# Adding expert outputs to the tokens' rows inside the scatter, one scatter at a time

### Which function is being tuned?

```python
x = x + attn_a(layernorm(x))      # 16 heads, blocks of 64 positions
x = x + ffn(layernorm(x))
x = x + attn_b(layernorm(x))      # toroidal bias, output projection
x = x + ffn(layernorm(x))

def ffn(x):
    flat_x = x.reshape(-1, C)                       # 4096 x 128
    top_vals, top_idx = top_k(flat_x @ Wr, 2)       # 8 experts, 2 a token
    rw = softmax(top_vals)
    combine = sum(rw[..., None] * one_hot(top_idx, 8), axis=1)
    g = einsum('nc,ech->neh', flat_x, Wg)           # hidden 512
    u = einsum('nc,ech->neh', flat_x, Wu)
    eo = einsum('neh,ehc->nec', silu(g) * u, Wd) / sqrt(12)
    return einsum('ne,nec->nc', combine, eo)
```

### What does the change do?

The scatter adds its rows onto the tokens' rows in HBM (`compute_op=ALU.add`): in the first expert stage onto `kept`, where the first attention has stored the residual rows, in the second onto `out`, where the second attention now stores its rows, one store for each tile of 128 tokens. A token's two experts now write the same row, so each scatter waits until the one before has landed. Rows of padding have places outside the 4096 tokens and are left out by the bounds check. The second attention reads `kept` alone; the loads of `expert_out`, `join` and the closing stage are gone.

```diff
 # constants
-    c[:, C_TOKEN:C_TAIL] = 2 * (np.arange(TILES) * P + p[:, None])
-    c[:, C_TAIL:C_HEAD] = 2 * (TOKENS + np.arange(EXPERTS + SPARE) * P + p[:, None])
+    c[:, C_TOKEN:C_OUT] = np.arange(TILES) * P + p[:, None]
+    c[:, C_OUT:C_TAIL] = p[:, None] % ROWS * POSITIONS + p[:, None] // ROWS * TILES + np.arange(TILES)
+    c[:, C_TAIL:C_HEAD] = TOKENS + np.arange(EXPERTS + SPARE) * P + p[:, None]
 # second_layer, SyncE
-            def fetch_outs(c):
-                if c >= 2:
-                    sp.wait_ge(joined, c - 1)
-                sp.dma_start(outs[c % 2][:, :, :].rearrange("p t c -> p (t c)"), crossed(d.outputs, c, BATCH))\
-                    .then_inc(outs_loaded[c % 2], 16)
-
             for c in range(QUADS):
-                sp.dma_start(kept[:, c, :, :].rearrange("p t c -> p (t c)"), crossed(d.kept, c, BATCH))\
-                    .then_inc(kept_loaded[c], 16)
-                fetch_outs(c)
+                sp.dma_start(kept[:, c, :, :].rearrange("p t c -> p (t c)"), crossed(d.kept, c, BATCH)).then_inc(loaded[c], 16)
+            for c in range(QUADS):
+                sp.wait_ge(summed, c + 1)
+                for t in range(BATCH):
+                    sp.dma_start(crossed(d.out, c, BATCH)[:, :, t * D:(t + 1) * D], k.stream[:, c * BATCH + t, 0:D]).then_inc(based, 16)
...
+            sp.wait_ge(based, 16 * TILES)
 # second_layer, VectorE
-            def join(c):
-
-                dve.wait_ge(kept_loaded[c], 16)
-                dve.wait_ge(outs_loaded[c % 2], 16 * (c // 2 + 1))
-                tile = k.stream[:, c * BATCH:(c + 1) * BATCH, 0:D]
-                nc.vector.tensor_tensor(tile, kept[:, c, :, :], outs[c % 2][:, :, 0:D], ALU.add).then_inc(half_joined, 1)
-                dve.wait_ge(half_joined, c + 1)
-                nc.vector.tensor_tensor(tile, tile, outs[c % 2][:, :, D:2 * D], ALU.add).then_inc(joined, 1)
...
-                dve.wait_ge(joined, c + 1)
+                dve.wait_ge(loaded[c], 16)
...
 # experts
+    total = (d.kept, d.out)[layer]
...
                 out_ready.wait(pool, n)
+                if 1 <= s < 3:
+                    pool.wait_ge(stored[1 - u], 16)
+                elif s >= 3:
+                    pool.wait_ge(stored[1 - u], (n + u) * 8)
                 settle(k, pool)
-                pool.indirect_dma_start(d.expert[:, :], bass.IndirectOffsetOnAxis(ap=place[s % 4][:, 0:1], axis=0),
-                                        out[u][:, :], None).then_inc(stored[u], 16)
+                pool.indirect_dma_start(total[:, :], bass.IndirectOffsetOnAxis(ap=place[s % 4][:, 0:1], axis=0),
+                                        out[u][:, :], None, bounds_check=TOKENS - 1, oob_is_err=False,
+                                        compute_op=ALU.add).then_inc(stored[u], 16)
...
-                nc.vector.scalar_tensor_tensor(place[v][:, :], rows[v][:, D + 1:D + 2], k.step_expert[:, bass.ds(n, 1)],
-                                               rows[v][:, D:D + 1], ALU.not_equal, ALU.add).then_inc(placed.sem, 1)
+                nc.vector.tensor_copy(place[v][:, :], rows[v][:, D:D + 1]).then_inc(placed.sem, 1)
 # build
-        stages = [(setup,), (first_layer,), (experts, 0), (second_layer,), (experts, 1), (combine,)]
+        stages = [(setup,), (first_layer,), (experts, 0), (second_layer,), (experts, 1)]
```

More of the change, by code:

```diff
@@ L52 @@
 REGION_ROWS = EXPERTS * REGION + SPARE * P
-C_IDENT, C_UPPER, C_BIAS, C_EYE, C_EXPERT, C_BASE, C_STEP, C_ROOT, C_TOKEN, C_TAIL, C_HEAD, C_END = (int(x) for x in np.cumsum(
-    [0, P, P, 32, 32, EXPERTS, EXPERTS, STEPS, 1, TILES, EXPERTS + SPARE, 4]))
+C_IDENT, C_UPPER, C_BIAS, C_EYE, C_EXPERT, C_BASE, C_STEP, C_ROOT, C_TOKEN, C_OUT, C_TAIL, C_HEAD, C_AFTER, C_END = (int(x) for x in np.cumsum(
+    [0, P, P, 32, 32, EXPERTS, EXPERTS, STEPS, 1, TILES, TILES, EXPERTS + SPARE, 4, STEPS]))
 ROW = D + 6
@@ L75, in constants @@
     c[:, C_ROOT] = -0.5
-    c[:, C_TOKEN:C_TAIL] = 2 * (np.arange(TILES) * P + p[:, None])
-    c[:, C_TAIL:C_HEAD] = 2 * (TOKENS + np.arange(EXPERTS + SPARE) * P + p[:, None])
-    c[:, C_HEAD:C_END] = (p[:, None] % 32) // HD == np.arange(4)
+    c[:, C_TOKEN:C_OUT] = np.arange(TILES) * P + p[:, None]
+    c[:, C_OUT:C_TAIL] = p[:, None] % ROWS * POSITIONS + p[:, None] // ROWS * TILES + np.arange(TILES)
+    c[:, C_TAIL:C_HEAD] = TOKENS + np.arange(EXPERTS + SPARE) * P + p[:, None]
+    c[:, C_HEAD:C_AFTER] = (p[:, None] % 32) // HD == np.arange(4)
+    c[:, C_AFTER:C_END] = 16 * ((np.arange(STEPS) + 1) // 2 - 1)
     return c
@@ L250, in _ @@
             nc.vector.tensor_copy(k.eye[:, :], k.const[:, C_EYE:C_EXPERT])
-            nc.vector.tensor_copy(k.stream[:, :, D], k.const[:, C_TOKEN:C_TAIL])
+            nc.vector.tensor_copy(k.stream[:, :, D], k.const[:, C_TOKEN:C_OUT])
             nc.vector.tensor_copy(k.tails[:, :, D], k.const[:, C_TAIL:C_TAIL + EXPERTS])
@@ L255, in _ @@
             nc.vector.tensor_copy(k.wqk[0][:, 1, :], raw[:, 1, :])
-            nc.vector.tensor_scalar(k.kbias[0][:, :], k.const[:, C_HEAD:C_END], cols[:, 1:2], None, ALU.mult)
+            nc.vector.tensor_scalar(k.kbias[0][:, :], k.const[:, C_HEAD:C_AFTER], cols[:, 1:2], None, ALU.mult)
             nc.vector.tensor_scalar(k.region[:, :], k.const[:, C_BASE:C_STEP], 1.0 / P, None, ALU.mult)
@@ L265, in _ @@
             nc.vector.tensor_copy(spread[:, :], bias[:, :].to_broadcast([P, P])).then_inc(bias_spread, 1)
-            nc.vector.tensor_scalar(k.kbias[1][:, :], k.const[:, C_HEAD:C_END], k.cols[:, 3:4], None, ALU.mult)
+            nc.vector.tensor_scalar(k.kbias[1][:, :], k.const[:, C_HEAD:C_AFTER], k.cols[:, 3:4], None, ALU.mult)
             nc.vector.tensor_scalar(k.wqk[1][:, 0, :], psF[:, 0:D], SCALE, None, ALU.mult)
@@ L389, in first_layer @@
         r.row_f, r.capped = side[:, 0:STEPS], side[0:1, TB // 2:TB // 2 + STEPS + 2 * BEHIND]
+        r.other = side[0:1, P:P + STEPS - 1]
         r.count_i, r.tiles_i = sb("count_i", [P, EXPERTS], I32), sb("tiles_i", [P, EXPERTS], I32)
@@ L946, in second_layer @@
         "inverted", "divided")
-    back, back_copied, mapped, summed, half_joined, joined, cleared, o_cleared = counted(
-        k, tag, "back", "back_copied", "mapped", "summed", "half_joined", "joined", "cleared", "o_cleared")
+    back, back_copied, mapped, summed, cleared, o_cleared, based = counted(
+        k, tag, "back", "back_copied", "mapped", "summed", "cleared", "o_cleared", "based")
     (stat2, moments2, rooted2, aggregated2, normed2, turned2, copied2, logits, taken, topped, indexed, hot_there, picked,
@@ L953, in second_layer @@
     sent, tails, totals, table_sem, gap_scaled = counted(k, tag, "sent", "tails", "totals", "table", "gap_scaled")
-    kept_loaded = counted(k, tag, *(f"kept{c}" for c in range(QUADS)))
-    outs_loaded = counted(k, tag, "outs0", "outs1")
+    loaded = counted(k, tag, *(f"loaded{c}" for c in range(QUADS)))
     psS = k.wide[0:2]
@@ L960, in second_layer @@
         two = lambda name, shape, dt=F32: [sb(f"{name}{u}", shape, dt) for u in range(2)]
-        outs = two("outs", [P, BATCH, TOPK * D])
         kept = sb("kept", [P, QUADS, BATCH, D])
@@ L1300, in _ @@
             last.then_inc(cleared, 1)
+            nc.vector.tensor_copy(k.stream[:, :, D], k.const[:, C_OUT:C_TAIL])
             number = k.const[:, C_EXPERT:C_BASE]
-            def join(c):
-                dve.wait_ge(kept_loaded[c], 16)
-                dve.wait_ge(outs_loaded[c % 2], 16 * (c // 2 + 1))
-                tile = k.stream[:, c * BATCH:(c + 1) * BATCH, 0:D]
-                nc.vector.tensor_tensor(tile, kept[:, c, :, :], outs[c % 2][:, :, 0:D], ALU.add).then_inc(half_joined, 1)
-                dve.wait_ge(half_joined, c + 1)
-                nc.vector.tensor_tensor(tile, tile, outs[c % 2][:, :, D:2 * D], ALU.add).then_inc(joined, 1)
             def measure1(c):
                 u = c % 2
-                dve.wait_ge(joined, c + 1)
+                dve.wait_ge(loaded[c], 16)
                 for t in range(BATCH):
-                    last = nc.vector.bn_stats(stats[u][:, t, :], k.stream[:, c * BATCH + t, 0:D])
+                    last = nc.vector.bn_stats(stats[u][:, t, :], kept[:, c, t, :])
                 last.then_inc(stat, 1)
@@ L1369, in add_map @@
                 tile = k.stream[:, c * BATCH:(c + 1) * BATCH, 0:D]
-                nc.vector.tensor_tensor(tile, psP[0].rearrange("p (t c) -> p t c", c=D), tile, ALU.add).then_inc(summed, 1)
+                nc.vector.tensor_tensor(tile, psP[0].rearrange("p (t c) -> p t c", c=D), kept[:, c, :, :], ALU.add).then_inc(summed, 1)
             def take(c):
@@ L1469, in _ @@
                     take(c - 3)
-                if 0 <= c + 5 < QUADS:
-                    join(c + 5)
                 if 0 <= c - 3 < QUADS:
@@ L1489, in normalise1 @@
                 for t in range(BATCH):
-                    last = nc.scalar.activation(norm[:, t, :], k.stream[:, c * BATCH + t, 0:D], ACT.Identity,
```

(3 more changed lines are left out.)

### Where does the old version spend its time?

The page is one execution under the profiler, slowest core; times in us unless marked ns, Lnnn a source line. Parts: engine busy times, 40 slices in busy tenths (PEclk is TensorE's granted clock), DMA queues, the critical chain, the costliest instruction groups (busy, mean ns, idle before and its releaser), DMA issues. The chain is left out here.

```text
span 928.8 us, 26975 instructions
## 1 busy us (share of the span) xinstructions
PE 745.2 (80%) x8818; PEld 602.2 (65%) x8819; DVE 513.9 (55%) x1827; ACT 479.9 (52%) x968; POOL 347.4 (37%) x406
## 2 busy tenths in 40 slices
PE   1699878784299999999777998876519999999970
PEld 1366555564188888888635777655408888888860
DVE  3498466675255555555346654452525655555534
ACT  0586544542166666666437755432116666666630
POOL 0664544446423333333432034344642333333330
PEclk9999777887599999999999989887659999999995
DMA  6133010111211111111153000010121111111117
GB/s 194 42 109 113 28 36 26 37 37 59 72 38 49 47 48 46 46 49 49 30 166 105 5 15 28 26 32 31 40 68 39 46 49 47 49 46 46 49 32 269
DMA packets 53547, 54.45 MB, mean 59 GB/s; under 512 B 8192, under 2 KB 43008, under 8 KB 53472
## 3 DMA queue, kind: packets, MB, share of 16 engines
q1 hardware_dynamic: 41024, 31.61, 12.5%
q0 software_dynamic: 8640, 18.11, 5.9%
q10 hardware_dynamic: 3808, 3.70, 1.2%
HBM read 29.51 MB, written 23.86 MB: 57 GB/s over the span
## 5 line engine op out<-in xcount | busy, mean ns | idle before, releaser
L1641 POOL DMA_INDIRECT expert_out<-moe_b_out,moe_b_place x71 | 68.0, 958 | 147.7 <-DVE moe_b_out L1797 147.7
L1641 POOL DMA_INDIRECT expert_out<-moe_a_out,moe_a_place x71 | 68.0, 957 | 146.0 <-DVE moe_a_out L1797 146.0
L1673 PE MATMUL wide<-wgu,moe_a_hi 128*128 x284 | 95.5, 417 | 0.0
L1673 PE MATMUL wide<-wgu,moe_b_hi 128*128 x284 | 94.5, 413 | 0.0
L1058 POOL DMA_INDIRECT routed<-stream,lb_place x64 | 62.5, 977 | 69.5 <-DVE lb_place L1431 19.4
L472 POOL DMA_INDIRECT routed<-stream,la_place x64 | 62.5, 977 | 39.6 <-DVE la_place L783 22.5
L1689 PE MATMUL wide<-wd,moe_a_hidT 128*128 x568 | 75.3, 276 | 1.3 <-DVE moe_a_out L1797 0.7
L1689 PE MATMUL wide<-wd,moe_b_hidT 128*128 x568 | 75.3, 276 | 1.3 <-DVE moe_b_out L1797 0.7
L1689 PEld LDWEIGHTS wide<-wd,moe_a_hidT 128*128 128x128 f32 x568 | 69.0, 192 | 2.0 <-issue 2.0
L1689 PEld LDWEIGHTS wide<-wd,moe_b_hidT 128*128 128x128 f32 x568 | 69.0, 192 | 2.0 <-issue 2.0
L1748 ACT ACTIVATE moe_a_glow<-wide 128x512 f32<-128x512 f32 x71 | 42.5, 598 | 44.6 <-PE wide L1673 44.6
(11 more groups left out here) (280 smaller groups left out, 1723.4 us busy)
## 6 DMA issues: line engine op xcount, KB each, us to landing
moe_a_rows<-routed SPq DMA_DIRECT2D x71, 67.0 KB
moe_b_rows<-routed SPq DMA_DIRECT2D x71, 67.0 KB
lb_outs<-expert_out SPq DMA_DIRECT2D x8, 512.0 KB
la_stage<-in_wg SPq DMA_DIRECT2D x8, 256.0 KB, 2.6
la_stage<-in_wu SPq DMA_DIRECT2D x8, 256.0 KB, 3.1
wd<-in_wd SPq DMA_DIRECT2D x8, 256.0 KB, 3.5
kept<-stream SPq DMA_DIRECT2D x8, 256.0 KB
lb_kept<-kept SPq DMA_DIRECT2D x8, 256.0 KB
```

The costliest lines, as they stand in the source:

```text
L1641: pool.indirect_dma_start(d.expert[:, :], bass.IndirectOffsetOnAxis(ap=place[s % 4][:, 0:1], axis=0), out[u][:, :], None).then_inc(stored[ ...
L1673: last = nc.tensor.matmul(ps[u][:, :], x[u][:, :], w(j, part), start=i == 0, stop=i == 2)
```

### What were the times without the change?

| | before |
|---|---|
| median of 3 runs | 931.25 us |
| profiled execution: time / span | 930.69 / 928.8 us |
| TensorE busy (mean granted clock 0.893) | 745.2 us, 80% |
| VectorE busy | 513.9 us, 55% |
| ScalarE busy | 479.9 us, 52% |
| GpSimd busy | 347.4 us, 37% |
| moved by DMA | 54.45 MB, 59 GB/s |

### What did the forecast say?

Expert stages were taken as bound by TensorE's steps, then by the chain of scatter landings at 3.7 us a step. 931 + 128 (chain) - 22 (closing stage) - 7 (second attention) = 1030 us, range 940 to 1130.

### What happened to the run time?

The kernel now needs 18.1% more time.

| | before | after |
|---|---|---|
| median | 929.47 us (10 runs) | 1097.88 us (10 runs, 1091.32 to 1104.01) |
| ratio, 95% interval | | 1.1807 [1.1767, 1.1847] |
| first expert stage, first to last scatter | 195.9 us | 293.5 us |
| last scatter of it to first of the second stage | 246.1 us | 246.2 us |
| second expert stage, first to last scatter | 195.7 us | 293.5 us |

The kernel is 18% slower: about 168 us. The lower rows are differences of the scatters' first and last start (the earlier trace rows for before) and, at the end, the spans, 928.8 and 1099.5 us. Each expert stage lost about 97.7 us, and the end won 24.4 us.

What follows compares the result with a forecast made beforehand.

Steps and rivals of the forecast that it cites:

- That the chain, not TensorE, would set the step: Expert stages: each scatter waits for its predecessor's landing, so the chain replaces TensorE's 2.80 us step with 3.7 us.
- The wait with plain scatters: Expert stages: landing 2.2 us plus GpSimd's 0.79 us from wait to start makes 2.99 us a step.
- The addition: Expert-stage scatters: reading the destination row first adds 0.4 to 1.4 us a link, most likely 0.7.
- The end: Program's end: the closing stage after the last scatter goes, saving 22 us.
- The second attention: Second layer's start: statistics no longer wait behind two additions and a 512 KB load of expert outputs, saving 7 us.
- The 32 base stores: Stores of base rows run beside the attention and cost nothing that shows.
- The way to the other side: Expert stages: wake within 0.2 us, addition 0.3 us, chain 2.7 us hidden, 903 us; faster by over 2% had chance 0.14.

### Why the forecast had the direction and the mechanism, but not the size

**Main cause.** The kernel got slower because each scatter waits for the landing of the one before, and the addition lengthens every link of that chain beyond TensorE's step. The step of an expert stage went from 2.80 to 4.19 us, 2 x 70 times: 195 us. With plain scatters and the wait alone the kernel took 979.41 us and 3.15 us a step; with the addition, no wait and eight tiles of places instead of four, 934.73 us and 2.81 us a step; with addition and wait both, 1123.66 us and 4.20 us a step. So the wait costs 50 us by itself, and the addition by itself, given enough tiles of places, 4.8 us by the medians (1.5 to 18.5 by the interval of the ratio). Together they cost 194 us, since in the chain all of the longer landing goes into the step. With only the loads, VectorE's additions and the closing stage removed the kernel took 903.58 us, 25.9 less than before. 194.2 - 25.9 is 168.3 us, and the change measured 1097.88 - 929.47 = 168.4. That the two agree to 0.1 us is luck: the intervals of the two runs are some 10 and 7 us to either side.

**That the chain, not TensorE, would set the step: held.** GpSimd's idle time before the first stage's 71 scatters ends with a landing in 66 cases, and in the step looked at the finished output tile lies there for 3.55 us (302.52 to 306.07).

**The wait with plain scatters, forecast at 2.99 us a step: 3.15 measured.** The sum was the landing, 2.2 us, and GpSimd's 0.79 us from the wait to the start. With the wait alone, the scatters of the first stage landed later than that (min, median and max):

```profile
DMA to landing us min/median/max: 2.2/2.4/2.6
```

In the stage's last steps, with no row loads beside it, this chain does run at 3.00 us; in the middle GpSimd's idle time is 0.16 us longer. That the row loads are what delays the landing fits this, but no run separates it. What the Trainium skill states in "DMA: Bandwidth & Descriptors", section "Anatomy of one DMA — SWDGE (gpsimd) path", fits the landing before the change: about 2.0 us fixed plus bytes over 436 GB/s, which for 64 KB is an estimate of 2.15 us; the trace before has 2.2 us.

**The addition, forecast at 0.7 us a link: 1.04 measured.** This is the term that was mis-sized: 4.19 - 3.15 = 1.04 us, within the stated 0.4 to 1.4 but half as much again as the likeliest value. The forecast thought of reading the row at the destination alone, had no row that prices it, and left GpSimd's own part at 0.96 us. But 0.60 us of the 1.04 lie on GpSimd itself, whose scatter went from 0.96 to 1.56 us; a run without the bounds check had the same 1.56, so they belong to the addition. The other 0.44 us come behind it: GpSimd's idle time before a scatter is 2.2 us with plain writes in the chain and 2.63 with the addition. So the part that was thought of came out near the low end of its range, a part that was not thought of was larger, and that their sum lies within the range is partly luck. Both sizes together, 0.34 us too little for the addition and 0.16 for the plain link, make 4.19 us in place of 3.7 (2.99 + 0.7, rounded up), and 0.49 x 140 = 69 us is about the whole distance from the forecast of 1030 us to the result.

**The end, forecast at 22 us: 24.4 measured.** 27.8 us lay between the last scatter and the end; 3.4 are left.

**The second attention, forecast at 7 us: no gain shown.** The work did start earlier. The timeline before has

```profile
461.81 1.28 ACT L1482 ACT_TABLE_LOAD   x1 [6.54 <-PEq L1608]
...
475.82 1.65 ACT L1490 ACTIVATE lb_norm<-stream,lb_nmr,lb_rstd 128x128 f32<-128x128 f32 x4 [12.50 <-POOL lb_nmr L1039]
```

and that of the changed kernel

```profile
559.51 1.28 ACT L1470 ACT_TABLE_LOAD   x1 [12.64 <-PEq L1597]
...
565.71 0.87 DVE L1306 BATCH_NORM_STATS2 lb_stats<-lb_kept 128x6 f32<-128x128 f32 x4
...
569.19 1.65 ACT L1478 ACTIVATE lb_norm<-lb_kept,lb_nmr,lb_rstd 128x128 f32<-128x128 f32 x4 [8.18 <-POOL lb_nmr L1037]
```

so the first normalisation starts 9.7 us behind ScalarE's table load; before it was 14.0 us. But the stage is not shorter by more than single profiles differ. From the last scatter of the first expert stage to the first of the second, it took 246.2 us in the changed kernel and 242.6 us with the removal alone; in the kernel before and in the four other runs, which kept the loads and VectorE's additions, it took 241.0 to 246.7 us. The run times say the same: the removal alone saved 25.9 us, and 24.8 of them lie behind the last scatter.

Busy times and granted clock of that stage's first two stretches (PE, weight loads, VectorE, ScalarE, GpSimd, then the clock) are, before,

```profile
461.80:511.80 50.00, 38.98 (x796) 21.92 (x796) 27.57 (x80) 28.47 (x52) 15.40 (x26) 0.94 0.40 128
511.80:571.80 60.00, 53.55 (x1494) 42.29 (x1479) 36.79 (x128) 41.28 (x77) 16.23 (x21) 0.93 0.05 15
```

after,

```profile
559.50:609.50 50.00, 43.79 (x796) 25.47 (x796) 18.18 (x67) 28.71 (x52) 14.18 (x26) 0.81 0.13 44
609.50:669.50 60.00, 53.86 (x1487) 42.52 (x1479) 35.59 (x126) 41.28 (x76) 16.27 (x21) 0.92 0.10 28
```

and with the removal alone

```profile
457.80:507.80 50.00, 41.85 (x875) 23.75 (x875) 20.45 (x71) 30.22 (x55) 14.19 (x26) 0.94 0.13 44
```

VectorE's share fell (27.57 to 18.18 us), as forecast, but TensorE got through the same 796 matmuls in the first 50 us of both kernels: at a mean granted clock of 0.81 it needed 43.79 us for them, at 0.94 it needed 38.98. With the removal alone, at 0.94, it got through 875. So the earlier start shows in these 50 us where the clock is the same, and not where it is lower; neither shows at the stage's end. The lower clock may belong to the chain: the three kernels in which scatters wait for each other have 0.74 to 0.84 in these 50 us, the four others 0.90 to 0.96, and in the 10 us before TensorE was busy for 0.3 to 1.9 us in the three and 3.0 to 5.1 us in the four. These are seven single profiles, and no run tests it. That VectorE's additions were mostly work beside TensorE, off the path, fits all this and is argued.

**The 32 base stores, put at nothing: nothing shows.** The stage that now holds them is as long as before, 246.2 and 246.1 us, though it lost loads as well and no run separates the two.

**The way to the other side, a chain of 2.7 us that hides under the step: didn't happen.** It needed GpSimd to start within 0.2 us of a landing and the addition to cost 0.3 us; plain scatters in a chain already took 3.00 us at their best, 0.8 us over the landing, and the addition cost 1.04. (The 903 us given for this way are 902 by their own terms, 931 - 29.)

### What carries over to other kernels?

A transfer that waits for its predecessor's landing has a pace of its own: the time from its start to its landing, which holds the engine's own time, and the way from the wait's end to the next start. Sum it and compare it with the step before trading two places and a later sum for one place: 2.80 us of step hid a 2.2 us landing with room to spare, and neither 3.15 nor 4.19 us of chain. Measure the landing of the very kind of transfer that the chain will hold: the plain one landed 2.2 us after its start, the adding one in the chain 3.3. The wait itself can't be dropped where two additions hit the same row: the Trainium skill, in "DMA: Bandwidth & Descriptors", section "Rules for kernel authors", states that an accumulating DMA reads its destination and writes it later, that another accumulate's write landing in between is lost, and that one has to wait for the earlier DMA's semaphore; no run here shows such a loss. And when a transfer gets longer without being waited for directly, look at how many buffers deep its source and its places are: the same addition cost 27.0 us with four tiles of places and, by the medians, 4.8 us with eight.

### What did the runs show of the hardware that was not expected?

- The addition costs GpSimd time: a scatter of 128 rows of 512 bytes took 0.96 us there as a plain write and 1.56 us as an addition, with or without the bounds check.
- It moves the same bytes in more packets: with all rows kept, GpSimd's queue carried 18.11 MB in 8640 packets with plain writes and 18.11 MB in 24544 with additions, (24544 - 8640)/142 = 112 more for each scatter; their packets took 5.9% of 16 engines' time over 928.8 us, and 12.0% over 1121.3 us. The bounds check, which leaves the padding rows out, took the bytes down to 17.20 MB and left the packets at 24544.
- Two additions to different rows can be under way at once. With no wait between them and four tiles of places, one was waited for until 3.64 us after its start (303.29 to 306.93), and the next had started at 305.41. With eight tiles of places they kept the pace of plain scatters, 2.81 us a step.
- In the changed kernel the last links were shorter than those in the stage's middle: the last three scatters start 3.5 us apart (1089.03, 1092.57 and 1096.09 us). Without the bounds check the last ones stayed 4.0 us apart. That padding rows in the last tiles, which the bounds check leaves out, are the reason is argued, not shown.
